# Attention with 16 heads of 8: queries and keys projected feature-major and spread over the contraction rows by DMA

### What is the reference?

```python
x = x + attn_a(layernorm(x), ...)     # route by top-k
x = x + ffn(layernorm(x), ...)        # 8 experts, one per token
x = x + attn_b(layernorm(x), w_qkv, w_out)
x = x + ffn(layernorm(x), ...)

# attn_b, B=16 batch rows, L=512, D=128, H=16 heads of Dh=8, all f32
qkv = einsum('bld,ed->ble', x, w_qkv); q, k, v = split(qkv, 3)
q, k = rope(q), rope(k)               # x*cos + rot(x)*sin, halves of 4
scores = einsum('blhd,bmhd->bhlm', q, k) / sqrt(Dh)
out = einsum('bhlm,bmhd->blhd', softmax(scores), v)
return einsum('bld,ed->ble', out, w_out)
```

### What does the change do?

Queries and keys are projected with features on the partitions: the weights are the stationary operand, in a plain copy and in one with the halves of each head swapped (`wp`). The rotation is then two products by tables turned once (`turn_t`) and a sum. The three bf16 parts go to DRAM (`kept`), and 12 DMAs each for queries and keys read them back into the contraction rows of `q_t` and `k_t`. The transposes of `stack`, and the copies behind them, are gone. `q_t`, `k_t` and `val` have three buffers. Input rows are loaded and normalised one row later in the pipeline than before. Values come from a projection of their own, copied into `val` by ScalarE. The product of probabilities and values runs over all 512 columns at once. The maxima use 48 contraction rows and the output projection uses the other PSUM bank.

```diff
+    kept = [[dram(f"kept{n}{k}", (P, 3, L), BF16) for k in range(2)] for n in range(2)]
...
-                def rotate_and_split(e, o, b, par):
...
+                def rotate_and_split(e, o, b, k):
+
+                    e.wait_ge(turn_ready, 2)
+                    e.wait_ge(proj_ready, PROJ * b + 2 * k + 2)
+                    o.mark(e.tensor_tensor(by_cos[k][:], raw_t[k][0][:], turn_t[0][:], ALU.mult))
+                    o.run(e.tensor_tensor(by_sin[k][:], raw_t[k][1][:], turn_t[1][:], ALU.mult))
+                    o.run(e.tensor_tensor(rest[k][:], by_cos[k][:], by_sin[k][:], ALU.add))
+                    need(e, parts_out[k], 16 * b)
+                    o.run(e.tensor_copy(parts[k][:, 0, :], rest[k][:]))
+                    o.run(e.tensor_tensor(rest[k][:], rest[k][:], parts[k][:, 0, :], ALU.subtract))
+                    o.run(e.tensor_copy(parts[k][:, 1, :], rest[k][:]))
+                    o.run(e.tensor_tensor(rest[k][:], rest[k][:], parts[k][:, 1, :], ALU.subtract))
+                    o.run(e.tensor_copy(parts[k][:, 2, :], rest[k][:]))
+                    e.sem_inc(parts_ready[k], 1)
...
+                        def spread(b, k):
+
+                            hold(sp, parts_ready[k], b + 1, passed)
+                            hold(sp, rows_set, 2 * min(b + 1, 3), passed)
+                            hold(sp, s_done, GH * STEPS * (b - 2), passed)
+                            to = (q_t, k_t)[k][b % 3]
+                            order = ((0, 0, 0, 1, 1, 2), (0, 1, 2, 0, 1, 0))[k]
+                            hold(sp, rows_in[k], 192 * (b - 1), passed)
+                            sp.dma_start(kept[b % 2][k], parts[k][:]).then_inc(parts_out[k], 16)
+                            hold(sp, parts_out[k], 16 * (b + 1), passed)
+                            kept_rows = kept[b % 2][k].rearrange("(a g d) s t -> a s d g t", a=2, d=DH)
+                            for a in range(2):
+                                for n in range(6):
+                                    at = a * SLOT + n * DH
+                                    sp.dma_start(to[at:at + DH, :, :], kept_rows[a, order[n]]).then_inc(rows_in[k], 16)
...
-                            if valid(c + 4):
-                                hold(sp, hn_ready, b + 3, passed)
-                                sp.dma_start(xb[par][:], srcv[:, TPB * (b + 4):TPB * (b + 5), :]).then_inc(xb_in[par], 16)
+                            if valid(c + 3):
+                                hold(sp, hn_ready, b + 2, passed)
+                                sp.dma_start(xb[1 - par][:], srcv[:, TPB * (b + 3):TPB * (b + 4), :]).then_inc(xb_in[1 - par], 16)
+                            if valid(c + 2):
+                                spread(b + 2, 0)
+                                spread(b + 2, 1)
                             if valid(c + 1):
-                                maxima(b + 1, 1 - par, 0)
+                                maxima(b + 1, 0)
...
-                        def keys(b, par, g):
-
-                            dve.wait_ge(keyT_done, PAIRS * b + g + 1)
-                            need(dve, s_done, last_score(b - 2, g))
-                            dve.tensor_copy(k_t[par][:, g, :], p_ab[:, 0:L]).then_inc(key_ready, 1)
...
-                        def queries(b, par, g):
-
-                            act.wait_ge(queryT_done, PAIRS * b + g + 1)
-                            need(act, s_done, last_score(b - 2, g))
-                            act.activation(q_t[par][:, g, :], p_bb[:, 0:L], ACT.Copy).then_inc(query_ready, 1)
...
-                        def turn_pair(b, par, g):
...
-                        def maxima(b, par, n):
+                        def maxima(b, n):
...
-                            if n % 8 == 0:
-                                pe.wait_ge(key_ready, PAIRS * b + g + 1)
-                                pe.wait_ge(query_ready, PAIRS * b + g + 1)
+                            if n == 0:
+                                for k in range(2):
+                                    pe.wait_ge(rows_in[k], 192 * (b + 1))
...
-                        def project_in(b, j):
...
+                        def project(b, i):
+
+                            shared("b", (proj_ready, PROJ * b + i + 1))
+                            if i == 4:
+                                for j in range(TPB):
+                                    last = pe.matmul(p_b[:, j * P:(j + 1) * P], hn_t[:, j * P:(j + 1) * P],
+                                                     wt[:, 2 * D:3 * D], start=True, stop=True)
+                            else:
+                                if i == 0:
+                                    pe.wait_ge(hnT_ready, b + 1)
+                                    pe.wait_ge(wp_ready, 2)
+                                last = pe.matmul(p_b[:], wp[:, i // 2, i % 2, :], hn_t[:], start=True, stop=True)
+                            last.then_inc(proj_done, 1)
...
-                                    if j in (1, 2):
+                                    if j == 1:
                                         if s == 0 and valid(c - 1):
-                                            values(b - 1, 1 - par, STEPS - 1, j - 1)
+                                            values(b - 1, 1 - par, STEPS - 1)
                                         if s and valid(c):
-                                            values(b, par, s - 1, j - 1)
+                                            values(b, par, s - 1)
...
+                                        if s in (3, 4, 5, 6) and valid(c + 2):
+                                            project(b + 2, s - 3)
...
+                                        if s == 10 and valid(c + 2):
+                                            project(b + 2, 4)
```

More of the change, by code:

```diff
@@ L838, in attention @@
                 hn_t = sb("hn_t", [P, L], to=own)
[L839 to L845, removed]
+                wide = sb("wide", [P, 2, TPB, D], to=own)
+                turn_t = [sb(f"turn_t{k}", [P, L], to=own) for k in range(2)]
+                wp = sb("wp", [P, 2, 2, D], to=own)
+                raw_t = [[sb(f"raw_t{k}{n}", [P, L], to=own) for n in range(2)] for k in range(2)]
+                by_cos, by_sin, rest = ([sb(f"{m}{k}", [P, L], to=own) for k in range(2)] for m in ("by_cos", "by_sin", "rest"))
+                parts = [sb(f"parts{k}", [P, PARTS, L], BF16, to=own) for k in range(2)]
                 tables = table_memory(1, own)
-                q_t = [sb(f"q_t{k}", [P, PAIRS, L], BF16, to=own) for k in range(2)]
-                k_t = [sb(f"k_t{k}", [P, PAIRS, L], BF16, to=own) for k in range(2)]
+                q_t = [sb(f"q_t{k}", [P, PAIRS, L], BF16, to=own) for k in range(3)]
+                k_t = [sb(f"k_t{k}", [P, PAIRS, L], BF16, to=own) for k in range(3)]
                 pads = sb("pads1", [P, E, ROW], to=own)
-                val = [sb(f"val{k}", [P, TPB * H * NV + VW - NV], to=own) for k in range(2)]
+                val = [sb(f"val{k}", [P, TPB * H * NV + VW - NV], to=own) for k in range(3)]
                 neg = sb("neg", [P, TPB, H], to=own)
@@ L881, in attention @@
                 w_in, w_done, w_ready, val_set = sem("w_in"), sem("w_done"), sem("w_ready"), sem("val_set")
-                stack_set = [sem(f"stack_set{k}") for k in range(2)]
+                rows_set, wide_ready, turn_done, turn_ready, wp_ready = (sem(m) for m in ("rows_set", "wide_ready", "turn_done", "turn_ready", "wp_ready"))
+                proj_done, proj_ready = sem("proj_done"), sem("proj_ready")
+                parts_ready, parts_out, rows_in = ([sem(f"{m}{k}") for k in range(2)] for m in ("parts_ready", "parts_out", "rows_in"))
                 xb_in = [sem(f"xb_in{k}") for k in range(2)]
@@ L1000, in _ @@
                     def _(pool):
-                        clear(pool, 0)
-                        clear(pool, 1)
-                        for k in range(2):
+                        pool.wait_ge(w_in, 48)
+                        for n in range(2):
+                            pool.tensor_copy(wide[:, n].rearrange("p j (r d) -> p j r d", d=DH),
+                                             rot[:, :, n * DH:(n + 1) * DH].unsqueeze(2).broadcast_to((P, TPB, H, DH)))\
+                                .then_inc(wide_ready, 1)
+                        for k in range(3):
                             pool.memset(val[k][:], 0.0).then_inc(val_set, 1)
-                        pool.wait_ge(val_set, 2)
-                        for k in range(2):
+                        pool.wait_ge(val_set, 3)
+                        for k in range(3):
                             pool.memset(by_head(val[k])[:, :, :, DH:DH + 1], 1.0).then_inc(val_set, 1)
[L1008 to L1018, removed]
                         def normalise(to, source, n, j, which):
@@ L1092, in _ @@
                         dve.tensor_copy(wt[:], p_a[:]).then_inc(w_ready, 1)
+                        dve.wait_ge(w_ready, 1)
+                        lo, hi = slice(0, DH // 2), slice(DH // 2, DH)
```

(102 more changed lines are left out.)

181 lines of the change are left out of this document (57 added, 124 removed).

### What did one profiled run look like?

One profiled execution on the slowest core, in us unless ns is written; L12 is line 12 of the kernel. 1 busy time (PEld: TensorE's weight loads), 2 busy tenths in 40 slices (PEclk: granted clock), 3 DMA queues, 4 the chain that ended last, 5 costly groups with the idle time before them and its releaser, 6 DMA issues. The chain is left out here.

```text
span 1524.8 us, 38838 instructions
## 1 busy us (share of the span) xinstructions
PE 1269.6 (83%) x11175; PEld 713.7 (47%) x11176; DVE 1190.7 (78%) x3507; ACT 952.3 (62%) x2115; POOL 707.4 (46%) x821
## 2 busy tenths in 40 slices
PE   5145289992699999999999999999999998819997
PEld 4135279981233334433333433433343343319997
DVE  6898256655899999989989989989989995136664
ACT  4257245550138877777777777787777787605554
POOL 3227635555532462653553563563563422144554
PEclk8655589995569999999999999999999999959999
DMA  8022423321000000000000000000000000023332
GB/s 235 0 88 93 124 85 102 103 83 37 1 2 16 16 17 2 30 31 2 30 31 2 30 31 2 30 31 5 26 24 13 13 23 23 1 70 102 102 103 68
DMA packets 59953, 69.65 MB, mean 46 GB/s; under 512 B 8939, under 2 KB 49188, under 8 KB 59812
## 3 DMA queue, kind: packets, MB, share of 16 engines
q1 hardware_dynamic: 47808, 40.50, 9.4%
q0 software_dynamic: 10752, 26.30, 5.2%
q10 hardware_dynamic: 1252, 1.08, 0.3%
HBM read 36.57 MB, written 30.49 MB: 44 GB/s over the span
## 5 line engine op out<-in xcount | busy, mean ns | idle before, releaser
L1124 DVE TENSOR_REDUCE neg<-p_max 128x1 f32<-128x512 f32 x1024 | 677.2, 679 | 71.3 <-PE p_max L1368 67.8
L1262 ACT ACTIVATE prob<-p_s 128x512 f32<-128x512 f32 x1024 | 591.0, 606 | 200.5 <-PE p_s L1326 189.7
L1368 PE MATMUL p_max<-k_t,q_t 64*128 64x512 bf16 x1024 | 372.6, 400 | 29.4 <-DVE neg L1124 26.1
L1326 PE MATMUL p_s<-q_t,k_t 64*128 64x512 bf16 x1024 | 374.0, 388 | 5.8 <-ACT prob L1262 5.4
L1342 PE MATMUL p_o<-prob,val 128*32 128x256 f32 x4096 | 328.5, 392 | 8.4 <-ACT o_t L1268 7.8
L781 ACT ACTIVATE hid<-p_hid,pack 128x128 f32<-128x128 f32 x576 | 164.6, 368 | 176.1 <-PE p_hid L741 176.1
L1368 PEld LDWEIGHTS p_max<-k_t,q_t 64*128 64x128 bf16 x1024 | 84.0, 94 | 309.2 <-DVE neg L1124 179.9
L1022 POOL TENSOR_SCALAR x_h<-image,n_scale,n_bias 128x128 f32<-128x128 f32 x64 | 28.0, 452 | 366.8 <-DVE n_bias L110 366.8
L750 PE MATMUL p_res<-w_sb,hid 128*128 x1152 | 154.7, 277 | 1.1 <-DVE res L708 1.1
L741 PE MATMUL p_hid<-xn_t,w_blk 128*128 128x128 f32 x1152 | 155.3, 279 | 0.0
L696 DVE COPY w_blk<-w_sb 128x512 f32 x144 | 61.6, 428 | 119.7 <-PE p_hid L741 84.0
(11 more groups left out here) (230 smaller groups left out, 1825.6 us busy)
## 6 DMA issues: line engine op xcount, KB each, us to landing
x_blk<-sorted SPq DMA_DIRECT2D x144, 128.5 KB, 2.0
xb<-x SPq DMA_DIRECT2D x16, 256.0 KB, 3.1
xr<-x SPq DMA_DIRECT2D x16, 256.0 KB, 2.8
q_t<-neg_t SPq DMA_DIRECT2D x192, 4.0 KB
sorted<-pads SPq DMA_DIRECT2D x2, 1028.0 KB, 7.0
w_sb<-in_L_ffn_W_dram SPq DMA_DIRECT2D x1, 2048.0 KB, 10.4
x<-res,x_ids POOLq DMA_INDIRECT x72, 2.3
out_dram<-res,x_ids POOLq DMA_INDIRECT x72, 2.3
```

The costliest lines, as they stand in the source:

```text
L1124: dve.tensor_reduce(neg[:, j, 2 * g + a:2 * g + a + 1], max_bank(n)[:], AX.X, ALU.max, negate=True)\
L1262: act.activation(prob[s % 2][:, k, :], p_s[k % 2][:], ACT.Exp, scale=SCALE)\
L1326: pe.matmul(p_s[k % 2][:], k_t[par][rows, h // 2, t * P:(t + 1) * P], q_t[par][rows, h // 2, :], start=True, stop=True).then_inc(s_done, 1)
L1368: pe.matmul(max_bank(n)[:], q_t[par][slot(a), g, j * P:(j + 1) * P], k_t[par][slot(a), g, :], start=True, stop=True).then_inc(max_done, 1)
```

### What were the times without the change?

| | before |
|---|---|
| median of 3 runs | 1533.68 us (1526.39 to 1533.81) |
| the profiled execution | 1526.58 us, its span 1524.8 us |
| TensorE matmul busy | 1269.6 us (83%) |
| VectorE busy | 1190.7 us (78%) |
| ScalarE busy | 952.3 us (62%) |
| GpSimd busy | 707.4 us (46%) |
| mean DMA rate | 46 GB/s |

### What was expected?

VectorE was taken to set the pace in attention rows, with TensorE close behind. From 1533.7 us, 16 rows at 3.5 us took off 56 and the start through DRAM added 8: about 1486 us, range 1455 to 1530.

### Did it help?

The kernel now needs 4.4% more time.

The changed kernel takes 1598.69 us (median of 4, 1593.68 to 1606.74) against 1533.62 us. The ratio is 1.0441, with a 95% interval of 1.0393 to 1.0488. The forecast was 1486 us, with a range of 1455 to 1530.

What follows compares the result with a forecast made beforehand.

Steps and rivals of the forecast that it cites:

- the two chains: GpSimd's rotation and split work, per row: about 9.4 us each with gaps, no longer than before.
- The gain per row: Steady attention rows: the three faster engines let a row go from 56 to about 52.5 us, 3.5 off, 16 times.
- The way through DRAM: Before the first attention row: writing parts to DRAM and reading them back adds some 8 us.
- The strongest danger named: Twelve 64 KB copies land slowly, the next row's first maximum waits: rows 59 us, 1580 in all; slower overall 0.13.
- The issue time: Sync queue: each DMA issue costs 0.573 us, 26 a row, so 15 us.

### Why was the prediction wrong?

**The main cause: GpSimd's rotation was moved onto the steps where VectorE is most crowded.** The forecast compared the lengths of GpSimd's work, found them equal, and left GpSimd out of the sum. The length was not the miss: about 18.8 us a row were forecast for the two chains with their gaps, and 15.9 us busy were measured. It never asked when that work runs. A batch row has 16 steps of four maxima each. Before, GpSimd's rotation and split ran mainly in steps 3 to 8, with 1.8 us of it in step 8. Now it waits for the projections and runs in steps 5 to 9, with 8.1 us in steps 8 and 9. At step 8 VectorE has, between two maxima, a copy of token numbers, the residual sum and a split cast, and the rest of the split behind them. Beside GpSimd's products that copy took 1.27 us instead of 0.16, and a 128x32 difference 0.94 instead of 0.18. With rotation and split narrowed to 8 of 512 columns, and everything else kept, the changed kernel took 1515.9 us instead of 1598.7, 82.8 us less, of which 6.8 are an earlier first maximum. A like narrowing of the old kernel saved 22.5 us (1532.2 to 1509.6). So GpSimd's work, 2.8 us a row shorter than before, costs 60 us more than it did, against a measured loss of 65 us. The number copies and the five operations of each split sum to 79 us in the trace of the changed kernel, to 51 in that of the old one, and with the narrowing to 41 in the changed kernel and 38 in the old one.

**The second half of that cause is the clock, which the forecast took as full.** In the row that was read closely, TensorE waited 2.05 us behind the stalled VectorE, then 1.07 us, and its granted clock fell from 2.4 to 1.2 GHz for 13.7 us, in which a matmul had 0.60 us instead of 0.39. The same two waits (2.03 to 2.06 and 1.06 or 1.07 us) stand in 11 of the 13 full rows. From the first to the last full row the clock was low for 131 us, against 4 before. Rows with 13.7 us at the lower clock took 61.6 us, rows with 3.4 us took 57.9, and both had the same 6.6 us in step 8; they differ in steps 9 to 11 only. So 10.3 us at the lower clock cost 3.7 us, 0.36 us each. With only the token-number copy put ahead of the rotation, and all work kept, the kernel took 1575.9 us, 22.8 us less, with 81 us at the lower clock. That shows the collision in the full kernel, and that one short operation counts: VectorE's copies and splits were only 9.1 us shorter, while the stretch from the first to the last maximum's reduction was 28.6 us shorter. In that run rows with the clock full throughout took 56.3 and 56.6 us, and rows with 13.7 us at the lower clock 60.2 and 60.4, 0.28 us lost for each.

The shares of the two can be estimated from the traces. With GpSimd narrowed the changed kernel took 84.0 us less in that stretch. VectorE's copies and splits are 38 us of it, if each of their microseconds counts in full; the 125 us less at the lower clock, at 0.28 to 0.36 us each, are another 35 to 45; together 73 to 83. For the moved copy the same sum is 9 and 14 to 18 us, 23 to 27 of the 28.6. In the old kernel, where the clock was full in these rows but for 4 us, and for 2 us with the narrowing, the stretch fell by 13.5 us and the operations by 13.8. By this estimate the longer operations cost some 24 us more in the new place than in the old one, and the lower clock 35 to 45.

The Trainium skill, GPSIMD Engine Reference, section 1, Specifications, says that GpSimd shares its SBUF interfaces with VectorE, and that contention arises with VectorE instructions in a two-port performance mode or with two SBUF inputs. The trace agrees: the SBUF copy and the difference of two SBUF tensors were held up, while the reductions out of PSUM kept 680 ns and the sum with a PSUM input 0.68 us. The Trainium skill, TensorE: Matmul & The Clock Gate, section HAM oscillation — how this bites in real kernels, describes a kernel whose waits for DMAs between bursts of matmuls bring the lower clock back each time. Here, too, it came back in every full row, but behind waits for VectorE, of 2.05 and 1.07 us in most.

**The gain per row was mis-sized too.** The forecast took 3.5 us off a row, because VectorE sets the pace and loses eight key copies at 410 ns. With GpSimd's rotation and split narrowed on both sides a row went from 55.1 to 54.3 us, 0.8 less, and that holds the gain of the undivided product of probabilities and values too. The copies started 0.34 us before the next operation and not 0.41 (924.36 to 924.70 us in the old trace), so they were worth 2.7 us. And most of that came back as waiting: in 100 us VectorE waited 12.8 us for the maxima's matmuls instead of 8.7. TensorE, 48 of 50 us busy before, was as near to being the limit as VectorE. With the rotation narrow on both sides, steps 3, 4 and 10, three of the five into which the change puts projections, took 3.73, 3.69 and 4.25 us against 3.46, 2.97 and 3.43: 1.8 us a row came back there of what the other steps saved.

**The start was mis-sized.** The way through DRAM was put at 8 us; the first reduction came 21.5 us later. The keys' 384 KB went out at 395.75 us and the reads behind it could be issued only at 403.80, since the queue was busy with the queries' reads; the last keys landed at about 416. With two copies instead of 24 the keys' read followed its write after 2.5 us and not 8, TensorE's first maximum came 18.7 us earlier, and VectorE's first reduction 12.8. The other 8.7 of the 21.5 us are still there in that run, in which VectorE clears buffers until 403.9 us.

**The strongest danger named was the wrong one.** The forecast's way to slower was that the copies out of DRAM land late and hold up each row, with 59 us a row. A row of 60.2 us is close to it, but with two copies instead of 24 it stayed 60.4 us (1591.0 us in all). The DMA work costs the start, not the rows. The issue time was over-sized as well: twelve copies went out in 4.1 us, 0.34 each, and not 0.573.

**What held.** The end of the kernel behind the last maximum changed little (5.0 us less), as supposed. The whole product of probabilities and values, which the sum left at zero, is by itself a gain: put alone into the old kernel it gave 1514.6 us, 0.9904 of the time before (0.9870 to 0.9938). In the changed kernel, halves or whole made no difference beyond the intervals (1593.9 and 1598.7 us).

What stays open is the exact split of the 60 us between VectorE's longer operations and the lower clock: the shares above are an estimate, and no run kept the whole collision and the full clock together. Why the clock comes back after 3.4 us in some rows and after 13.7 in others is open as well.

### What carries over to other kernels?

When a change moves work of GpSimd, look at where in the period it lands and what VectorE does then: compare the duration of VectorE's short SBUF operations with and without GpSimd beside them (0.16 against 1.27 us here), not only the two engines' busy totals. Where two engines are both near full, taking 3 us from one brings only what the other leaves, so read the waits of both. And read the granted clock by row: here, behind extra waits of 2.05 and 1.07 us, rows in which it stayed low for 13.7 us took 3.7 us longer than rows in which it came back after 3.4.

### What was not expected of the hardware?

A copy of four int32 numbers per partition took as long as the GpSimd operation that it ran into: median 1.26 us in the changed kernel, 0.16 us alone. 128x512 reductions out of PSUM were not touched (679 ns in the old kernel, 680 in the changed one, 682 with GpSimd narrowed). The granted clock fell in every full row, in most of them behind waits of 2.05 and 1.07 us, while TensorE still counted as 2.95 and 3.93 us busy of 5 in the windows of the row shown; in the old kernel, with step 8 only 1.9 us shorter, it stayed full. With the number copy moved ahead of the rotation the two waits were 0.81 and 0.85 us in most rows, and the clock still fell in or behind them in 10 of the 13 full ones. 24 copies of 64 KB were issued in 4.1 us a dozen, but a 384 KB write put behind the first dozen took 8 us to land, against a median of 3.6 us for such a write.
